# Two graph-attention layers after layernorm: the last layer's input as one fp32 tensor with plain fp32 matmuls, in place of an fp32r pair with three matmuls each

**Profile.** The page is one execution under the profiler, slowest core; times in us unless marked ns, Lnnn a source line. Parts: engine busy times, 40 slices in busy tenths (PEclk is TensorE's granted clock), DMA queues, the critical chain, the costliest instruction groups (busy, mean ns, idle before and its releaser), DMA issues.

```text
span 1465.9 us, 33294 instructions
## 1 busy us (share of the span) xinstructions
PE 1271.7 (87%) x12464; PEld 1027.2 (70%) x12464; DVE 1207.0 (82%) x2379; ACT 894.1 (61%) x1586; POOL 622.9 (42%) x607
## 2 busy tenths in 40 slices
PE   4769889888998988899898989988898998889786
PEld 2548768676776867677686867867686786778564
DVE  5679797988979798897989889798888989878573
ACT  4656567575666766566676666667655676665421
POOL 2345343363534435363443535345353543635220
PEclk8879999999999999999999999999999999999887
DMA  5000000101000010101101011010100001000000
GB/s 154 16 30 16 30 30 2 44 17 45 16 30 30 2 45 16 44 16 30 31 2 44 16 31 31 6 39 16 45 16 30 30 2 44 1 16 1 1 15 15
DMA packets 27981, 38.26 MB, mean 26 GB/s; under 512 B 1456, under 2 KB 18992, under 8 KB 27824
## 3 DMA queue, kind: packets, MB, share of 16 engines
q1 hardware_dynamic: 27824, 36.05, 7.8%
HBM read 27.66 MB, written 8.39 MB: 25 GB/s over the span
## 4 chain that ended last, share of the span: by engine, by line
PE 42%; DVE 27%; issue 18%; POOL 9%; ACT 2%; DVEq 0%; DMA 0%; POOLq 0%; ACTq 0%
PE b_o L1073 14%; DVE weights L758 7%; PE a_o L1057 6%; PE a_o L1044 4%; PE b_m L952 3%; POOL X L355 3%; PE b_o L960 2%; PE a_g L1024 2%; DVE HIGH L744 2%; PE b_o L961 2%; PE b_o L962 2%; PE b_m L1098 2%; DVE v_store L692 2%; POOL GLOWS L347 2%; POOL LOWS L345 2%
## 5 line engine op out<-in xcount | busy, mean ns | idle before, releaser
L466 ACT ACTIVATE SIGN<-a_g,SC_a 128x512 bf16<-128x512 f32 x512 | 309.5, 694 | 26.7 <-PE a_g L1024 26.5
L1073 PEld LDWEIGHTS b_o<-V,weights 128*128 128x128 f32 x2048 | 263.0, 212 | 18.4 <-issue 18.4
L1073 PE MATMUL b_o<-V,weights 128*128 128x129 f32 x2048 | 274.8, 298 | 0.5 <-DVE V L733 0.5
L758 DVE SCALAR_TENSOR_TENSOR weights<-GB,SC_b,MASK 128x512 f32<-128x512 f32 x256 | 251.5, 1043 | 14.7 <-ACT GB L488 14.7
L1057 PE MATMUL a_o<-PARTS,HIGH 128*128 128x66 bf16 x6144 | 210.7, 194 | 25.3 <-DVE HIGH L744 25.3
L1057 PEld LDWEIGHTS a_o<-PARTS,HIGH 128*128 128x128 bf16 x6144 | 201.1, 98 | 43.6 <-issue 29.5
L345 POOL TENSOR_TENSOR LOWS<-MS,SS 128x132 f32<-128x132 f32 x128 | 83.4, 652 | 232.7 <-ACT SS L475 232.3
L744 DVE TENSOR_TENSOR HIGH<-SIGN,NOEDGE 128x2048 bf16<-128x2048 bf16 x128 | 161.0, 1267 | 14.1 <-ACT SIGN L466 13.8
L488 ACT ACTIVATE GB<-b_g 128x512 f32<-128x512 f32 x80 | 47.8, 597 | 175.1 <-PE b_g L1024 173.6
L1089 PE MATMUL b_o<-V,weights 128*128 128x257 f32 x512 | 126.6, 396 | 21.9 <-DVE OUT L808 16.3
L960 PE MATMUL b_o<-W_high,GT_high 128*128 128x256 f32 (+1 forms) x384 | 131.6, 343 | 0.4 <-DVE V L733 0.3
(11 more groups left out here) (165 smaller groups left out, 2630.0 us busy)
## 6 DMA issues: line engine op xcount, KB each, us to landing
ADJ<-in_adj_dram SPq DMA_DIRECT2D x16, 1024.0 KB, 5.3
X<-in_x_dram SPq DMA_DIRECT2D x16, 512.0 KB, 3.8
out_dram<-OUT SPq DMA_DIRECT2D x16, 512.0 KB, 2.9
V<-in_L_gnn_W_dram SPq DMA_DIRECT2D x2, 512.0 KB, 8.5
WP<-in_L_gnn_W_proj_dram SPq DMA_DIRECT2D x1, 256.0 KB
weights<-in_L_gnn_W_att_dram SPq DMA_DIRECT2D x1, 256.0 KB
weights<-in_L_gnn_att_dst_dram SPq DMA_DIRECT2D x1, 256.0 KB, 9.0
weights<-in_L_gnn_att_src_dram SPq DMA_DIRECT2D x1, 256.0 KB, 8.6
```

Source lines behind the costliest of these rows:

```text
L466: ins = act.activation(SIGN[h % 2][:, b, :], a_g.t[:], ACT.Sign, scale=-1.0, bias=SC["a"][:, b, LO + h:LO + h + 1])
L758: ins = dve.scalar_tensor_tensor(W[q][:, b, :], GB[q][:], SC[s][:, b, LO + hh:LO + hh + 1], MASK[p][:, b, :], ALU.max, ALU.mult)
L1073: ins = pe.matmul(bk.t[:, at:at + F1 + 1], W[(p + h) % 2][:, j, b * P:(b + 1) * P], V1[:, j, h, :], start=(j == 0), stop=(j == NB - 1))
```

**Old kernel.**

| | before |
|---|---|
| time, median of 3 (lowest to highest) | 1459.62 us (1459.35 to 1460.39) |
| profiled execution, span from first to last instruction | 1465.9 us |
| TensorE matmul busy | 1271.7 us, 87% |
| VectorE busy | 1207.0 us, 82% |
| ScalarE busy | 894.1 us, 61% |
| GpSimd busy | 622.9 us, 42% |
| mean granted TensorE clock | 0.941 of full speed |

**Task.**

```python
def gat_layer(x, mask, W, a_src, a_dst, bias, concat):
    xl = (x @ W).reshape(B, N, H, F)
    asrc = jnp.einsum('bnhf,hf->bnh', xl, a_src)
    adst = jnp.einsum('bnhf,hf->bnh', xl, a_dst)
    e = leaky_relu(asrc[:, :, None, :] + adst[:, None, :, :], 0.2)
    e = jnp.where(mask[..., None], e, NEG_INF)
    attn = softmax(e, axis=1)
    out = jnp.einsum('bsdh,bshf->bdhf', attn, xl)
    ...
    return out + bias

h = relu(layernorm(x))
x = x + L0(h, adj)                       # 8 heads of 32
h = relu(layernorm(x))
h = elu(gat_layer(h, mask, W1, ...))     # 4 heads of 128, concatenated
h = gat_layer(h, mask, W2, ...)          # 1 head of 256
x = x + h
```

**Change tried.**

`GT` becomes one fp32 tensor, written by one operation (VectorE) or two (GpSimd) for each head instead of three or four. `score_rows("c")` and `project2` use it with the unsplit `W2` and `rows_w["c"]`, one plain fp32 matmul for each product. Stage b keeps its fp32r pair, now in tensors of its own; `W2` gets its own place too, and the split of `W2` and of its score weights in the setup is gone. The rest of the diff are renamings for the one split that is left.

```diff
...
         RL = y_store[:, NB * F1 + N:NB * F1 + 2 * N]
         Hn = {"a": XN, "b": y_store[:, 0:NB * D].rearrange("p (b d) -> p b d", b=NB)}
 
-        GT = [sb("GT_high", [P, FB, N], F32R), sb("GT_low", [P, FB, N], F32R)]
+        GT = sb("GT", [P, FB, N])
         HT_a = sb("HT_a", [P, KB, N])
-        HT_b = [g[:, 0:KB] for g in GT]
+        HT_b = [sb("HT_b_high", [P, KB, N], F32R), sb("HT_b_low", [P, KB, N], F32R)]
         heads = {"a": H0, "b": H1, "c": 1}
         top = {t: sb("top_" + t, [LO + H0, 1]) for t in "abc"}
         atop = {t: sb("atop_" + t, [H0, 1]) for t in "abc"}
...
 
                 pool.wait_ge(s_ex.sem, s_ex.after(n, h + 1))
                 pool.tensor_tensor(EX, EX, one[:].to_broadcast([P, N]), ALU.subtract).then_inc(s_em.sem, 1)
-                pool.wait_ge(s_em.sem, s_em.after(n, 3 * h + 1))
-                pool.tensor_tensor(GT[0][:, h, :], EX, RL, ALU.add).then_inc(s_em.sem, 1)
-                pool.wait_ge(s_em.sem, s_em.after(n, 3 * h + 2))
-                pool.tensor_tensor(EX, EX, GT[0][:, h, :].bitcast(F32), ALU.subtract).then_inc(s_em.sem, 1)
-                pool.wait_ge(s_em.sem, s_em.after(n, 3 * h + 3))
-                pool.tensor_tensor(GT[1][:, h, :], EX, RL, ALU.add).then_inc(s_gt.sem, 1)
+                pool.wait_ge(s_em.sem, s_em.after(n, h + 1))
+                pool.tensor_tensor(GT[:, h, :], EX, RL, ALU.add).then_inc(s_gt.sem, 1)
 
             def rest(n):
 
...
             def elu(n, h):
 
                 dve.wait_ge(s_ex.sem, s_ex.after(n, h + 1))
-                dve.scalar_tensor_tensor(GT[0][:, h, :], EX, -1.0, RL, ALU.add, ALU.add).then_inc(s_el.sem, 1)
-                dve.wait_ge(s_el.sem, s_el.after(n, 2 * h - 1))
-                dve.scalar_tensor_tensor(EX, EX, -1.0, GT[0][:, h, :].bitcast(F32), ALU.add,
-                                         ALU.subtract).then_inc(s_el.sem, 1)
-                dve.wait_ge(s_el.sem, s_el.after(n, 2 * h))
-                dve.tensor_tensor(GT[1][:, h, :], EX, RL, ALU.add).then_inc(s_gt.sem, 1)
+                dve.scalar_tensor_tensor(GT[:, h, :], EX, -1.0, RL, ALU.add, ALU.add).then_inc(s_gt.sem, 1)
 
             def h_low(n, k, bk):
 
...
                     if h >= 2 and A and not Bt:
                         fold("bc"[h - 2], 0)
                         fold("bc"[h - 2], 1)
-                        split_weights("bc"[h - 2])
+                        if h == 2:
+                            split_weights()
                 if A:
                     outputs0(na, 0)
                 if Bt:
...
 
             def score_rows(t, n, bk, use):
                 claim(bk, n, use)
-                if t == "a":
-                    factors = [(rows_w["a"][:, k, :], HT_a[:, k, :]) for k in range(KB)]
+                if t == "b":
+                    high, low = HT_b
+                    factors = [pair for k in range(KB) for pair in (
+                        (rows_w1_high[:, k, :], high[:, k, :]),
+                        (rows_w1_high[:, k, :], low[:, k, :]),
+                        (rows_w1_low[:, k, :], high[:, k, :]))]
                 else:
-                    high, low = HT_b if t == "b" else GT
-                    factors = [pair for k in range(KB if t == "b" else FB) for pair in (
-                        (rows_w_high[t][:, k, :], high[:, k, :]),
-                        (rows_w_high[t][:, k, :], low[:, k, :]),
-                        (rows_w_low[t][:, k, :], high[:, k, :]))]
+                    src, nk = (HT_a, KB) if t == "a" else (GT, FB)
+                    factors = [(rows_w[t][:, k, :], src[:, k, :]) for k in range(nk)]
                 if not started(n):
-                    done = folded["a"] if t == "a" else split_w[t]
+                    done = split_w if t == "b" else folded[t]
                     pe.wait_ge(done.sem, done.after(0, done.per_batch))
                 for i, (w, h) in enumerate(factors):
                     ins = pe.matmul(bk.t[0:LO + heads[t], :], w, h, start=(i == 0), stop=(i == len(factors) - 1))
                 ins.then_inc(bk.full.sem, 1)
-
-            def project(out, src, t, nk, b):
-
-                high, low = src
-                for k in range(nk):
-                    hb, lb = high[:, k, b * P:(b + 1) * P], low[:, k, b * P:(b + 1) * P]
-                    pe.matmul(out, hb, W_high[t][:, k, :], start=(k == 0), stop=False)
-                    pe.matmul(out, hb, W_low[t][:, k, :], start=False, stop=False)
-                    ins = pe.matmul(out, lb, W_high[t][:, k, :], start=False, stop=(k == nk - 1))
-                return ins
 
             def transpose_scalars(t, n, rows_bank, rows_use, bk, use):
                 pe.wait_ge(rows_bank.free.sem, rows_bank.free.after(n, rows_use))
...
                 claim(bk, n, b // 2)
                 if b < 2 and started(n):
                     pe.wait_ge(s_fin.sem, s_fin.after(n - 1, 3 + b))
-                project(bk.t[:], HT_b, "b", KB, b).then_inc(bk.full.sem, 1)
+                high, low = HT_b
+                for k in range(KB):
+                    hb, lb = high[:, k, b * P:(b + 1) * P], low[:, k, b * P:(b + 1) * P]
+                    pe.matmul(bk.t[:], hb, W1_high[:, k, :], start=(k == 0), stop=False)
+                    pe.matmul(bk.t[:], hb, W1_low[:, k, :], start=False, stop=False)
+                    ins = pe.matmul(bk.t[:], lb, W1_high[:, k, :], start=False, stop=(k == KB - 1))
+                ins.then_inc(bk.full.sem, 1)
 
             def project2(n, half):
                 bk = b_o[half]
                 claim(bk, n, 6)
                 for j in range(2):
                     b = 2 * half + j
-                    ins = project(bk.t[:, j * F2:(j + 1) * F2], GT, "c", FB, b)
+                    for k in range(FB):
+                        ins = pe.matmul(bk.t[:, j * F2:(j + 1) * F2], GT[:, k, b * P:(b + 1) * P], W2[:, k, :],
+                                        start=(k == 0), stop=(k == FB - 1))
                 ins.then_inc(bk.full.sem, 1)
 
             def transpose_mask(n, p):
...
```

More of the change, by code:

```diff
@@ L85, in gnn_kernel @@
         WP = sb("WP", [P, KB, D])
-        W_high = {"b": sb("W1_high", [P, KB, H1 * F1], F32R), "c": sb("W2_high", [P, FB, F2], F32R)}
-        W_low = {"b": sb("W1_low", [P, KB, H1 * F1], F32R), "c": sb("W2_low", [P, FB, F2], F32R)}
+        W1_high = sb("W1_high", [P, KB, H1 * F1], F32R)
+        W1_low = sb("W1_low", [P, KB, H1 * F1], F32R)
+        W2 = sb("W2", [P, FB, F2])
         C0 = K0 + 1
@@ L100, in gnn_kernel @@
                   "c": sb("rows_w2", [P, FB, LO + 1])}
-        rows_w_high = {"b": sb("rows_w1_high", [P, KB, LO + H1], F32R), "c": sb("rows_w2_high", [P, FB, LO + 1], F32R)}
-        rows_w_low = {"b": sb("rows_w1_low", [P, KB, LO + H1], F32R), "c": sb("rows_w2_low", [P, FB, LO + 1], F32R)}
+        rows_w1_high = sb("rows_w1_high", [P, KB, LO + H1], F32R)
+        rows_w1_low = sb("rows_w1_low", [P, KB, LO + H1], F32R)
         batt = sb("batt", [H0, 1])
@@ L165, in gnn_kernel @@
         W1 = w_store[:, 0:KB * H1 * F1].rearrange("p (k o) -> p k o", k=KB)
-        W2 = w_store[:, KB * H1 * F1:KB * H1 * F1 + FB * F2].rearrange("p (k o) -> p k o", k=FB)
         V2 = V1[:].rearrange("p b h c -> p (b h c)")[:, 0:NB * (F2 + 1)].rearrange("p (b c) -> p b c", b=NB)
@@ L181, in gnn_kernel @@
         folded = {t: signal("folded_" + t, 2) for t in "abc"}
-        split_w = {t: signal("weights_split_" + t, 4) for t in "bc"}
+        split_w = signal("weights_split_b", 4)
         s_hth = signal("ht_high_b", KB)
-        s_el = signal("elu_steps_dve", 2 * (H1 - 1))
         cst = signal("cst")
@@ L225, in gnn_kernel @@
         s_ex = signal("exp_done", H1)
-        s_em = signal("elu_steps_pool", 3)
+        s_em = signal("elu_steps_pool")
         s_gt = signal("gt_done", H1)
@@ L253, in _ @@
                 (W1, w1.rearrange("(k p) o -> p k o", p=P), wb_in),
-                (W2, w2.rearrange("(k p) o -> p k o", p=P), wb_in),
+                (W2[:], w2.rearrange("(k p) o -> p k o", p=P), wb_in),
                 (att1[:, 0], att_dst1.partition_broadcast(P), wb_in),
@@ L604, in fold, with split_weights @@
                 dve.tensor_reduce(rows_w[t][:, :, s * LO:s * LO + nh], pr, AX_X, ALU.add).then_inc(folded[t].sem, 1)
[L606 to L615, removed]
+            def split_weights():
+                w32 = rows_w["b"]
+                dve.wait_ge(folded["b"].sem, folded["b"].after(0, 2))
+                dve.tensor_copy(W1_high[:], W1).then_inc(split_w.sem, 1)
+                dve.tensor_copy(rows_w1_high[:], w32[:]).then_inc(split_w.sem, 1)
+                dve.wait_ge(split_w.sem, split_w.after(0, 2))
+                dve.tensor_tensor(W1_low[:], W1, W1_high[:].bitcast(F32), ALU.subtract).then_inc(split_w.sem, 1)
+                dve.tensor_tensor(rows_w1_low[:], w32[:], rows_w1_high[:].bitcast(F32),
+                                  ALU.subtract).then_inc(split_w.sem, 1)
             def statistics(t, n, src):
```

**Estimate beforehand.** TensorE was taken to end last where the change acts, with a chain of waits behind head 7's sums. +2.04 less some 1.5 us a graph gave +8 us over 16 graphs, less 2 for setup: 1465.5 us, likeliest 1457 to 1473.

**After the run.** Change in run time: +0.26%.

The changed kernel took 1465.4 us (median of 20 runs, 1463.44 to 1470.55), the kernel before 1460.87 us (also of 20): a ratio of 1.0026, 95% interval 1.0016 to 1.0036, so slower by 4.5 us. The change took 87 us of work off VectorE and 85 us off GpSimd and moved the time by a third of a per cent the other way.

A forecast was written before the change was run, and what follows sets the result against it.

The forecast's parts named there:

- A plain fp32 matmul costs more than three fp32r ones: Last layer's score rows and projection on TensorE: fewer but dearer matmuls, +0.74 and +1.30, together +2.04 us a graph.
- Two waits for VectorE go: Behind the head loop: waits before head 6's sums (0.74 us) and the score rows (0.85 us) vanish, 1.5 us or so.
- the three terms: Per graph: score rows +0.74 us, projection +1.30 us, less 1.5 us or so of waits; head 7's sums about 0.5 us later.
- Inside the head loop TensorE is packed: Head loop: TensorE has no slack there, so VectorE's shorter elu wins nothing.
- Some 2 us less in the setup: Setup: the second weight split is no longer needed, some 2 us less.
- 8 us in all the graphs: Head 7's sums start about 0.5 us later each graph, +8 us over 16 graphs.
- The forecast's counter case: VectorE's relief moves later starts by another microsecond a graph, head 7's sums 0.5 us sooner, 1451 us; faster: chance 0.17.

**Why the prediction was right.**

The main cause of the outcome is that two large effects cancel: the plain fp32 matmuls alone made the kernel 35.5 us slower (1496.5 against 1461.0 us), the shorter elu alone made it 33.5 us faster (1427.5 us), and together they measured 4.5 us slower (1465.4 against 1460.9 us).

- *A plain fp32 matmul costs more than three fp32r ones, +2.04 us a graph in the score rows and the projection.* Right. The trace has +0.74 us for the score rows and +1.25 us for the projection, since a plain fp32 matmul of 256 columns takes 439 ns and three fp32r ones 360. All of it lies on the path: the next graph's work waits for the head that stands behind it in TensorE's order, and GpSimd's wait for that head is 10.98 us where it was 9.52.
- *Two waits for VectorE go, of 0.74 and 0.85 us, 1.5 us or so.* Right: the stretch ahead of the score rows is 1.55 us shorter. Net, the three terms give +0.44 us a graph, where about 0.5 was forecast.
- *Inside the head loop TensorE is packed, and the elu's relief wins nothing.* Right for the kernel as it is, but for a reason that the prediction did not see, for TensorE is not packed there. It waits 2.5 to 3.4 us for the first head's outputs in each graph, its clock falls to the lower level, and that part of the loop takes 8.2 to 9.8 us where it takes 6.6 at full clock. With that wait filled with other matmuls, which keeps the clock up there, the shorter elu alone is worth 55.3 us and not 33.5, and the whole change makes the kernel 34.5 us faster (1467.6 to 1433.0 us). So of the 87 us of VectorE work that the change saves, 33.5 us went into the price of the matmuls, some 22 more lay behind the fallen clock, and the rest was not on the path in any run.
- *Some 2 us less in the setup, and the two ends of the program like the middle.* Mis-sized. The weight split that is gone moved the first graph's start by 3.7 us, and the last two graphs, where little else covers the elu, took 4.0 and 3.7 us less in the trace, where the prediction had charged each 0.5 us more. Together with 0.9 us in the first graph this is 12 us in the traces, not 2 (and 10.8 us between the traces of the two kernels with the wait filled).
- *8 us in all the graphs.* The 13 graphs from the second on took 1132.9 us after and 1122.8 before in the traces, +10.1 us; the arithmetic of the terms makes up 13 x 0.44 = 5.7 of it, the rest is mostly the clock, which fell for longer in six of twelve graphs where it did so in three before. These parts add up to -2.3 us, the difference of the two spans, and not to the measured +4.5, because the traced execution of the kernel before was itself some 7 us slower than its median. Were the 12 us at the ends and the 5.7 us of the terms the same in a median execution, some 11 us would be left for the clock and the rest (an estimate). So that the forecast of +6 us (8 less 2) lies near the measured +4.5 us is partly luck: the larger gain at both ends was set off by a clock term that the sum did not have. How much of the 4.5 us is the clock's share in the median execution stays open, for there is one trace of each kernel.

The forecast's counter case, that VectorE's relief brings forward the sums of layer 0's last head (head 7) by 0.5 us a graph, did not happen in this kernel. With the wait filled in both kernels it did, by 1.9 us a graph (66.1 us from the low part of stage b's input to the end of the projection, against 68.0).

**What to carry to other kernels.**

Price a matmul in each type by the distance from start to start of a neighbour of the same shape in the trace, not by counting instructions: here one for three is dearer. When one change shortens one engine and lengthens another, run each half alone, for a difference of 4.5 us can hide 33.5 and 35.5. And where an engine's relief brings nothing, ask what makes the other engine slow just there: a short wait that drops TensorE's clock can cost about its own length again (3.0 to 3.2 us behind waits of 3.2 to 3.4 here), and filling it pays in full only if the engines that TensorE then meets can keep up and the clock does not stay down longer at another wait.

**What the runs showed of the hardware.**

In the kernel after, a wait of TensorE of 3.26 us was followed by a granted clock of 0.66 over the next ten microseconds; with the wait filled the clock was 1.00. After a wait of 2.59 us, in the graph ahead of it, it was 0.83. The Trainium skill, "TensorE: Matmul & The Clock Gate", part 1, describes this gate, which throttles an idle TensorE to half rate and is released by activity; the traces agree. The same part puts the price of the ramp at under 1% of a typical kernel; here, where the clock falls again in nearly every graph, the fillers won 32.4 of 1465.4 us, 2.2%, so the measurement decides.

What the same fillers brought depends on the rest of the kernel: 32.4 us in the changed kernel, 15.2 with the shorter elu alone, 6.7 with the plain fp32 matmuls alone, and a loss of 6.6 us in the kernel before. The traces show two things that take the gain back: with the long elu TensorE waits for VectorE later in the loop (1.7 and 1.2 us a graph), and with fp32r matmuls in the last layer the clock stays down longer at an earlier wait (0.7 to 0.8 us a graph). The changed kernel has neither.
